# Two-layer block (deformable attention, convolutional attention, experts): projection reordered, the experts' answers scattered where they are made

### Which function is being tuned?

```python
# x: (2, 64, 64, 256); everything float32
x = x + conv_attention(group_norm(x), ...)     # samples 9 points per group by bilinear gathers
t = x.reshape(2, 4096, 256)
h = layer_norm(t)
q, k, v = conv1d(h, Wq), conv1d(h, Wk), conv1d(h, Wv)      # 3 taps, 256 -> 256, plus biases
ctx = softmax(q k^T / sqrt(32)) v                          # 8 heads of 32
t = t + h + conv1d(ctx, Wo) + bo
g = layer_norm(t).reshape(8192, 256)                       # tokens
probs = softmax(g @ gate_w + gate_b); idx = argmax(probs); prb = max(probs)
pos = rank of the token among those of its expert; kept = pos < 1280
buf[idx, pos] = g                                          # 8 experts x 1280 rows
y = relu(buf @ w1 + b1) @ w2 + b2
t = t + nan_to_num(y[idx, pos] * prb * kept, posinf=1e4, neginf=-1e4)
```

### What was edited?

In the projection, h of all tiles is kept, the residual base is summed in two large operations behind the transposes' input, the steps go values, keys, queries, and the value tiles are turned, copied and stored within the key steps. The mixing stage stores t2 also to the output. In the routing stage each row of the experts' buffer gets 8 more values (probability and token number plus one, the rest zero). The experts' stage is written out for 8 experts without loops; ScalarE scales each answer tile, VectorE cleans it and adds it to rows of t2 that GpSimd fetched by token number, and GpSimd scatters the sum to the output; rows without a token get a number beyond the output and are dropped. The combining stage is gone. Left out below are the constants, the zero fill's size, and the bodies of the tensor program (unchanged but for the written-out loop) and of ScalarE's first two loops in the experts' stage; of the experts' stage only new and common lines stand here.

```diff
         bo = r.sb("bo", [P, C])
-        h = [r.sb(f"h{i}", [P, C]) for i in range(2)]
+        h = r.sb("h", [P, NT, C])
         hi = [r.sb(f"hi{i}", [P, QB], F32R) for i in range(2)]
...
         names = ("Wq", "Wk", "Wv")
-        STEPS = 6
+        KINDS = (2, 2, 1, 1, 0, 0)
+        STEPS = len(KINDS)
         EDGES = 4 - LEFT - RIGHT
...
             sp.dma_start(bo[:, :], d["bo"].to_broadcast([P, C])).then_inc(bo_in, 16)
-            for i, name in enumerate(names):
+            for i in (2, 1, 0):
                 for tap in range(3):
-                    sp.dma_start(w[:, i, tap, :, :], d[name][tap].rearrange("(h p) n -> p h n", p=P)).then_inc(consts, 16)
+                    sp.dma_start(w[:, i, tap, :, :], d[names[i]][tap].rearrange("(h p) n -> p h n", p=P)).then_inc(consts, 16)
             sp.dma_start(wb[:, :, :], d["bqkv"]).then_inc(consts, 16)
-            sa.sync(sp, pieces(0))
-            sp.wait_ge(base_made, OWN)
+            sa.sync(sp, pieces(1))
+            sp.wait_ge(base_made, 1)
             sp.dma_start(s["base"][b, OWN * c:OWN * c + OWN].rearrange("t p n -> p t n"), x[:, LEFT:LEFT + OWN, :])\
                 .then_inc(base_out, 16)
-            for k in range(4):
+            for k in range(2, STEPS):
+                kind, m = KINDS[k], k % 2
                 sa.sync(sp, pieces(k + 1))
-                sp.wait_ge(lo_made, k + 1)
-                m = k % 2
-                if k < 2:
+                sp.wait_ge(lo_made, k - 1)
+                if kind == 0:
                     dst = s["q"][b].rearrange("(h q) r n -> h q r n", q=QBS)[4 * m:4 * m + 4, c]
...
                     sp.dma_start(dst[:, j * HD:(j + 1) * HD, :], part[m][:, :].bitcast(F32)).then_inc(parts_out[m], 16)
-                if k >= 2:
+                if kind == 1:
                     sp.wait_ge(diff_lo_made, m + 1)
...
                         sp.dma_start(dst[:, j * HD:(j + 1) * HD, :], part[m][:, :].bitcast(F32)).then_inc(diff_out, 16)
-            for m in range(CH):
-                sa.sync(sp, pieces(STEPS))
-                sp.wait_ge(va_made, 2 * m + 2)
-                sp.dma_start(s["v"][b, 4 * m:4 * m + 4, :, c * OWN * (HD + 1):(c + 1) * OWN * (HD + 1)]
-                             .rearrange("h p n -> p h n"), va[m][:, :, :, :].rearrange("p h k n -> p h (k n)"))\
-                    .then_inc(va_out, 16)
+                    sp.wait_ge(va_made, 2 * m + 2)
+                    sp.dma_start(s["v"][b, 4 * m:4 * m + 4, :, c * OWN * (HD + 1):(c + 1) * OWN * (HD + 1)]
+                                 .rearrange("h p n -> p h n"), va[m][:, :, :, :].rearrange("p h k n -> p h (k n)"))\
+                        .then_inc(va_out, 16)
             sa.sync(sp, upto)
...
                 for half in range(CH):
-                    mm = pe.transpose(ps_v[j % 2][:, half * P:(half + 1) * P], h[j % 2][:, half * P:(half + 1) * P], keep.ident[:, :])
+                    mm = pe.transpose(ps_v[j % 2][:, half * P:(half + 1) * P], h[:, j, half * P:(half + 1) * P], keep.ident[:, :])
                 mm.then_inc(hT_mm, 1)
...
             for k in range(STEPS):
-                kind, m = divmod(k, 2)
+                kind, m = KINDS[k], k % 2
 
...
                     pe.wait_ge(act_got, k - 1)
-                    pe.wait_ge(lo_made, k - 1)
+                if k >= 4:
+                    pe.wait_ge(lo_made, k - 3)
                 for half in range(QB // CHUNK):
...
                 mm.then_inc(conv_mm, 1)
+                if kind == 1:
+                    for j in range(2):
+                        if m:
+                            pe.wait_ge(va_made, j + 1)
+                        for i in range(4):
+                            mm = pe.transpose(ps_v[j][:, i * P:(i + 1) * P], vT[m][:, (4 * j + i) * P:(4 * j + i + 1) * P],
+                                              keep.ident[:, :])
+                        mm.then_inc(vT_mm, 1)
                 sa.tensor(pe, pieces(k + 1))
-            for m in range(CH):
-                pe.wait_ge(act_got, 4 + m + 1)
-                for j in range(2):
-                    if 2 * m + j >= 2:
-                        pe.wait_ge(va_made, 2 * m + j - 1)
-                    for i in range(4):
-                        mm = pe.transpose(ps_v[j][:, i * P:(i + 1) * P], vT[m][:, (4 * j + i) * P:(4 * j + i + 1) * P],
-                                          keep.ident[:, :])
-                    mm.then_inc(vT_mm, 1)
             sa.tensor(pe, upto)
...
             for k in range(STEPS):
-                kind, m = divmod(k, 2)
+                kind, m = KINDS[k], k % 2
                 act.wait_ge(conv_mm, k + 1)
-                if kind == 1:
+                if kind == 0:
                     act.wait_ge(parts_out[m], 48)
...
             norm.dve(dve, x, 1e-5, {0: x_in[0], NT // 2: x_in[1]})
+            for j in range(NT):
+                dve.tensor_scalar(h[:, j, :], x[:, j, :], norm.mean[:, j:j + 1], norm.rstd[:, j:j + 1],
+                                  ALU.subtract, ALU.mult).then_inc(h_made, 1)
+            sa.vector(dve, pieces(0))
             dve.wait_ge(bo_in, 16)
-            own = 0
-            for j in range(NT):
-                xt = x[:, j, :]
-                if j >= 2:
-                    dve.wait_ge(hT_mm, j - 1)
-                dve.tensor_scalar(h[j % 2][:, :], xt, norm.mean[:, j:j + 1], norm.rstd[:, j:j + 1],
-                                  ALU.subtract, ALU.mult).then_inc(h_made, 1)
-                if LEFT <= j < LEFT + OWN:
-                    dve.wait_ge(h_made, j + 1)
-                    t = Tally(dve, norm.chain, norm.steps + own)
-                    t.link(dve.tensor_tensor(xt, xt, h[j % 2][:, :], ALU.add))
-                    dve.tensor_tensor(xt, xt, bo[:, :], ALU.add).then_inc(base_made, 1)
-                    own += 1
-            sa.vector(dve, pieces(0))
-            for k in range(4):
-                kind, m = divmod(k, 2)
+            dve.wait_ge(h_made, NT)
+            own = x[:, LEFT:LEFT + OWN, :]
+            t = Tally(dve, norm.chain, norm.steps)
+            t.link(dve.tensor_tensor(own, own, h[:, LEFT:LEFT + OWN, :], ALU.add))
+            dve.tensor_tensor(own, own, bo[:, :].unsqueeze(1).to_broadcast([P, OWN, C]), ALU.add).then_inc(base_made, 1)
+            sa.vector(dve, pieces(2))
+            for k in range(2, STEPS):
+                kind, m = KINDS[k], k % 2
                 dve.wait_ge(act_got, k + 1)
...
                                              in1=later[:, :], op0=ALU.add, op1=ALU.subtract).then_inc(diff_made, 1)
-                if kind == 1:
+                else:
                     dve.wait_ge(parts_out[m], 48)
...
                         .then_inc(diff_lo_made, 1)
+                    dve.wait_ge(edges, EDGES)
+                    for j in range(2):
+                        dve.wait_ge(vT_mm, 2 * m + j + 1)
+                        dve.tensor_copy(va[m][:, :, 4 * j:4 * j + 4, 0:HD].rearrange("p h k n -> p k h n"),
+                                        ps_v[j][:, :].rearrange("p (k h n) -> p k h n", k=4, h=4)).then_inc(va_made, 1)
                 sa.vector(dve, pieces(k + 1))
-            sa.vector(dve, pieces(STEPS))
-            for m in range(CH):
-                for j in range(2):
-                    dve.wait_ge(vT_mm, 2 * m + j + 1)
-                    dve.tensor_copy(va[m][:, :, 4 * j:4 * j + 4, 0:HD].rearrange("p h k n -> p k h n"),
-                                    ps_v[j][:, :].rearrange("p (k h n) -> p k h n", k=4, h=4)).then_inc(va_made, 1)
             sa.vector(dve, upto)
...
             sp.dma_start(s["t2"][b].rearrange("t p n -> p t n"), x[:, :, :]).then_inc(t_out, 16)
+            sp.dma_start(out[b].rearrange("(t p) n -> p t n", p=P), x[:, :, :]).then_inc(t_out, 16)
             with sp.Fori(0, TURNS) as i:
...
                         .then_inc(h_out[u], 16)
-            sp.wait_ge(t_out, 16)
+            sp.wait_ge(t_out, 32)
             for u in range(SLOTS):
...
         ALL = B * TILES
-        h = r.sb("h", [P, ALL, C])
+        h = r.sb("h", [P, ALL, ROW])
         upper, ones = r.sb("upper", [P, P]), r.sb("ones", [P, P])
...
         to_row = r.sb("to_row", [P, ALL], U32)
+        number = r.sb("number", [P, ALL])
         ps_rank, ps_each = r.ps("ps_rank", [P, 512]), r.ps("ps_each", [P, 512])
...
             gate = keep.gate[:, :, :]
-            dve.wait_ge(consts, 64)
+            t.link(dve.memset(h[:, :, C:], 0.0))
+            dve.wait_ge(consts, 80)
             t.link(dve.tensor_reduce(top[:, :], gate, AX_X, ALU.max))
...
             t.link(dve.tensor_scalar(kept[:, :], place[:, :], float(CAP), None, ALU.is_lt))
-            tt(keep.answer_w[:, :], prob[:, :], kept[:, :], ALU.mult)
+            t.link(dve.tensor_copy(h[:, :, C], prob[:, :]))
+            t.link(dve.tensor_copy(h[:, :, C + 1], number[:, :]))
 
...
             tt(row[:, :], expert[:, :], place[:, :], ALU.add)
-            t.link(dve.tensor_copy(keep.answer_row[:, :], row[:, :]))
```

(189 more changed lines are left out.)

94 lines of the change are left out of this document (5 added, 89 removed).

### What does the profiler show before the change?

How to read it: one execution, slowest core, us unless ns; L and a number is a source line. 1 busy time by engine, 2 the same in 40 slices (tenths; PEclk the granted TensorE clock), 3 DMA queues, 4 the chain that set the end, 5 groups by cost and what they waited for, 6 DMA issues and landing times. The chain is left out here.

```text
span 10177.7 us, 94519 instructions
## 1 busy us (share of the span) xinstructions
PE 7458.0 (73%) x30870; PEld 4058.6 (40%) x30870; DVE 5262.8 (52%) x9576; ACT 3731.9 (37%) x5426; POOL 5092.0 (50%) x4768
## 2 busy tenths in 40 slices
PE   7623325754893799879999687968997999764894
PEld 3611212453442344434444344434443444332663
DVE  7555554564564566656666456646633666321003
ACT  2100001311561366526666244625662555400221
POOL 1078776677676677767777676767500000002003
PEclk9866667877896799979999898989997999876997
DMA  3854335675543555455454555545413111232223
GB/s 130 307 143 107 101 113 164 201 263 192 150 140 116 156 151 142 137 156 150 133 145 136 163 154 159 143 151 148 118 39 101 42 46 38 49 101 98 76 67 109
DMA packets 681109, 1331.69 MB, mean 131 GB/s; under 512 B 173351, under 2 KB 418108, under 8 KB 665504
## 3 DMA queue, kind: packets, MB, share of 16 engines
q0 software_dynamic: 229632, 631.22, 22.1%
q1 hardware_dynamic: 432608, 619.58, 19.9%
q10 hardware_dynamic: 18432, 75.51, 1.8%
HBM read 1018.55 MB, written 307.68 MB: 130 GB/s over the span
## 5 line engine op out<-in xcount | busy, mean ns | idle before, releaser
L660 POOL DMA_INDIRECT sa_slot<-s_table,sa_rec x4608 | 4900.7, 1064 | 2364.1 <-issue 1417.7
L1668 DVE CUSTOM_DVE_ANT_0 a_above<-a_late,a_above 128x512 f32<-128x512 f32 x1600 | 1102.2, 689 | 1437.5 <-PE a_late L1520 1326.8
L1600 ACT ACTIVATE a_p<-a_s 128x1024 f32<-128x1024 f32 x1600 | 1628.2, 1020 | 120.5 <-PE a_s L1558 118.7
L1575 PE MATMUL a_ctx<-a_p,a_v 128*64 128x512 f32 x6400 | 1560.5, 608 | 82.2 <-issue 81.8
L1609 ACT ACTIVATE a_above<-a_diff 128x512 f32<-128x512 f32 x1600 | 957.8, 599 | 1754.7 <-PE a_diff L1508 1496.0
L815 PE MATMUL sa_sums<-keep_ident,sa_vals 128*128 128x128 f32 x4608 | 683.7, 299 | 775.2 <-DVE sa_vals L758 775.2
L1558 PE MATMUL a_s<-a_q,a_k 98*128 98x512 f32 x3200 | 1043.7, 410 | 0.0
L706 DVE TENSOR_TENSOR sa_slot<-sa_slot,sa_q 128x1152 f32<-128x1152 f32 x512 | 693.4, 1354 | 628.4 <-DMA sa_slot<-s_table,sa_rec 628.2
L815 PEld LDWEIGHTS sa_sums<-keep_ident,sa_vals 128*128 128x128 f32 x4608 | 613.2, 156 | 864.2 <-DVE sa_vals L758 791.3
L1508 PE MATMUL a_diff<-a_kd,a_q 96*128 96x512 f32 x1600 | 721.0, 451 | 303.7 <-DMA a_q<-s_q 261.3
L1520 PE MATMUL a_late<-a_k,a_q 96*128 96x512 f32 x1600 | 811.7, 507 | 149.4 <-DVE a_pair_max L1668 147.4
(11 more groups left out here) (272 smaller groups left out, 7973.0 us busy)
## 6 DMA issues: line engine op xcount, KB each, us to landing
sa_slot<-s_table,sa_rec POOLq DMA_INDIRECT x4608, 3.3
s_table<-t_rows ACTq DMA_DIRECT2D x64, 1024.0 KB, 7.5
a_q<-s_q SPq DMA_DIRECT2D x160, 384.0 KB, 4.4
s_part<-a_o SPq DMA_DIRECT2D x160, 256.0 KB, 2.4
t_qwin<-s_dwq SPq DMA_DIRECT2D x64, 512.0 KB, 7.2
t_kvwin<-s_dwkv SPq DMA_DIRECT2D x64, 386.0 KB, 9.2
a_kd<-s_kd SPq DMA_DIRECT2D x128, 192.0 KB, 4.9
a_o<-s_part SPq DMA_DIRECT2D x96, 256.0 KB, 2.9
```

The lines of the kernel that those rows point to most:

```text
L660: pool.indirect_dma_start(out=self.slot[g][:, k, :, :, :].rearrange("p c a n -> p (c a n)"), out_offset=None, in_=self.s["table"][n // TIL ...
L1575: mm = pe.matmul(self.ps_ctx[i * 2 * HD:(i + 1) * 2 * HD, :], self.v_and_ones(run.head, kb), self.p[slot % P_SLOTS][:, i * CHUNK:(i + 1) * ...
L1600: act.activation(self.p[slot % P_SLOTS][:, :], self.ps_s[slot % 2], ACT.Exp, scale=float(HD) ** -0.5).then_inc(self.exped, 1)
L1668: dve.tensor_tensor_reduce(above, self.ps_late, above, 1.0, LOWEST, ALU.add, ALU.max, self.pair_max[:, t, j:j + 1]).then_inc(self.late_got, 1)
```

### What were the times without the change?

| what | before |
|---|---|
| median time of three runs | 10183.41 us |
| profiled execution: time / span | 10179.44 us / 10177.7 us |
| PE busy | 7458.0 us (73%) |
| DVE busy | 5262.8 us (52%) |
| ACT busy | 3731.9 us (37%) |
| POOL (GpSimd) busy | 5092.0 us (50%) |
| POOL, 4608 gathers of the sampling (L660) | 4900.7 us, 1064 ns each |
| POOL, 64 gathers of the combining stage (L2499) | 95.7 us, 1496 ns each |
| mean granted TensorE clock | 0.861 |

### What did the forecast say?

The serial end after the experts, and GpSimd's sampling pace in the projections, were taken as limits; 128 - 7 - 20 + 70 = 171 us less gave 10012 us, range 9945 to 10080.

### Faster or slower?

New time over old: 1.0027, so close to no change.

| what | before | after |
|---|---|---|
| median time | 10173.28 us | 10203.45 us |
| range, 15 runs each | 10163.24 to 10188.19 | 10191.15 to 10219.21 |
| ratio after / before | | 1.0027, 95% interval 1.0019 to 1.0035 |
| span of the profiled execution | 10177.7 us | 10208.0 us |
| PE / DVE / ACT / POOL busy | 7458.0 / 5262.8 / 3731.9 / 5092.0 us | 7469.0 / 5326.9 / 3744.5 / 5176.7 us |

A forecast was written before the change was run, and what follows sets the result against it.

The forecast's parts named there:

- the projections save 70 us: Eight projection stages: faster transposes and value tiles turned early save 12 us each, part lost to sampling; 70 us in all.
- The combining stage goes, 128 us less at the end, 7 us back in the experts: Kernel's end: 17 us remain instead of 144.6; ScalarE's scaling after each expert's last tile costs TensorE about 1 us.
- The mixing stages cost 20 us more: Mixing stages: each writes 4.2 MB more ahead of its h stores, 10 us of delay each, 20 us.
- the transposes of h: Projection stages: with all h kept, 1.24 us a tile becomes some 0.75, saving 4 us a stage.
- the turning of value tiles: Projection stages: turning value tiles early takes transposes, copies and the v store off the end, about 8 us.
- GpSimd paces the sampling: Projection stages: GpSimd hardly pauses but at barriers, so part of 12 us per stage is lost where sampling limits.
- The strongest way to slower: Experts and projections: missed TensorE cadence plus 20 us stalls per projection eat the gain, 10230 us; slower had chance 0.02.
- Its other half: Experts, in the way to slower: GpSimd's transfers and ScalarE's detour make DVE miss TensorE's 3.45 us cadence by 2 us in 80 tiles.

### Why was the prediction wrong?

The forecast was 10012 us with a range of 9945 to 10080; measured were 10203.45 us, against 10173.28 before (ratio 1.0027, that is within 0.3%, to which a chance of 0.03 was given; faster had 0.95). The step that failed is "the projections save 70 us": the eight projection stages took 134.7 us more. The main cause is this: each of them ends when its stores have drained, these stores run at 105 GB/s on four of the sixteen DMA engines (DMA share 0.26) and need some 85 us from the first one on (the last stage, without sampling), and the new order puts two steps (values) with nothing to store yet ahead of them. In the last stage the first store moved from 35.6 to 52.3 us into the stage and the stage grew from 120.8 to 138.1 us; all eight grew by 134.7 us in sum. With the order put back and all else of the change kept, the kernel took 10056.13 us; with the order kept and the same stores cut by head, so that they ran at 196 to 281 GB/s in the last stage, it took 9922.68 us. With both it took 9913.55 us.

Point by point:

- **The combining stage goes, 128 us less at the end, 7 us back in the experts.** Right for the end: from the last bias add to the end of the span it is 16.7 us, 17 were forecast, 144.6 before. The give-back was mis-sized: it is 14.7 us, not 7. From the first load of the experts to the last bias add it is 612.0 us before and 626.8 after. The forecast counted ScalarE's detour alone, and that costs some 4.5 us: the kernel with the queries first again and all else of the change kept took 616.5 us here, with TensorE's matmul times as before. The other 10 us are falls of TensorE's clock, which the forecast did not have (told below). Net 113.2 us instead of 121.
- **The mixing stages cost 20 us more.** The mechanism was right, the h stores wait behind 4.2 MB more in each: a wait of 11.9 us in the first stage where 3.3 us were before. Both together grew by 14.4 us. With the change's other parts but the old projection the kernel took 10077.23 us, 1.1% under before: this term and the one above it, 101 us in the forecast, are sound in sum.
- **The projections save 70 us.** This step failed, and in its sign. Two gains were counted rightly: the transposes of h went from 1.24 us a tile to 0.6, and the turning of value tiles left the end. The second could gain nothing: before, the value tiles were ready at 7801.9 us, and their stores were issued at 7818.1, behind the key stores. The forecast took the end of the stage for the work behind the last matmul, "about 8 us" of transposes, copies and one store. In the timeline before, the last stage's last matmul of the projection ends near 7798.7 us and the next stage begins at 7834.3; between them stand five store issues of 2.4 to 4.8 us each for keys computed long before, and the value stores last. A stage that runs 36 us past its last matmul with hardly an engine at work is waiting for its stores. What counts in such a stage is when the first store starts and how fast they drain, and the change moved the first one 17 us back.
- **GpSimd paces the sampling, so part of a projection's gain would be lost.** In neither of the two kernels was it the brake: behind the sixth stage's barrier it stood 46.5 us before and 57.1 us after, waiting for the stores. But it is the next limit. With the stores cut by head, its gathers ran until 9 to 11 us before the end of the first four projection stages, where the last store had been issued 21 to 37 us before it, and these became only 19 to 31 us shorter, the other four 44 to 47 us. What a projection stage lost or gained passed in full to the total: the attention stages and all else between the projections took 6169.0 us before and 6167.0 after, and 6161 us where, with the stores cut by head, the projection stages became 284 us shorter in sum.
- **The strongest way to slower** named the right place, "q stored last stalls ScalarE and the sampling behind the key stores by 20 us in each projection", at a chance of 0.02. The size was nearly right, 17 us per stage, and that is luck, for the mechanism was not: with tiles of its own for the queries, and no wait of ScalarE or VectorE for the key stores, the kernel took 10204.71 us, no less. Its other half, that VectorE's cleaning misses TensorE's cadence, did not come: ten answer tiles follow one another every 3.45 us as before, and the scatters take 1.0 us each, not the 2.7 us of a gather in the rows of before.

Why four engines: the destination of these stores is a pattern of 4 heads by 32 rows by 1024 numbers. The Trainium skill, "DMA: Bandwidth & Descriptors", section "Why a DMA increments its semaphore by 16 and not by 1", says that a transfer is given the largest number of engines, up to 16, that divides the outermost dimension of both of its patterns: 128 partitions and 4 heads give 4, and 32 partitions and 32 rows, with the stores cut by head, give 16. The traces agree: the share is 0.26 (4 of 16 is 0.25) with the stores whole and 0.69 to 0.94 with them cut.

Left open: why the kept h saved 12.7 us instead of 33 in the eight stages with queries first, since the part behind the first store grew in the stages with sampling; and why that part is shorter there with the new order (36.4 us in sum).

### What carries over to other kernels?

Before reordering a stage, compare its last matmul with its last store: where it runs on for tens of microseconds with no engine busy, its stores and their rate set its length, and a step with nothing to store must not go ahead of the first store. A DMA share that stays at one low value (here 0.26) over many stretches, with store issues of 5 us and more, was here the sign that each transfer used a part of the engines; cutting the transfers so that 32 rows stand outermost in place of 4 heads gave 281 us, more than all that the change set out to gain. Then look for the next limit: in four of the eight stages it was GpSimd's gathers. The longest wait of a compute engine for a store may be only the shadow of slow stores: removing it changed nothing.

### What did the runs show of the hardware?

- A store of 512 KB whose destination's outer dimension is 4 moves at 105 GB/s with 0.26 of the DMA engines busy, beside TensorE at full clock or at half; the same bytes in four stores of 128 KB to the same places (64 KB for the key differences) move at 196 to 281 GB/s. The first three stores of a chain are issued in 0.5 to 1.8 us, the later ones mostly in 2 to 5 us, the time that 256 to 512 KB take at 105 GB/s (2.5 to 5.0 us): the issue waits for what lies ahead.
- TensorE's granted clock fell at some of the seams between experts (where the transposes of the next expert's rows follow the last answer tile). At the first one TensorE was 3.46 of 5 us busy, with 0.96 us idle while ScalarE scaled an answer tile and copied the first turned tiles; it was then granted 0.50 (1.2 GHz) for some 5 us. Busy time by stretch, after, at the first seam:

```profile
9650.00:9655.00 5.00, 5.00 (x24) 4.41 (x24) 3.87 (x11) 0.51 (x1) 0.97 (x1) 1.00 0.15 52
9655.00:9660.00 5.00, 3.46 (x20) 2.16 (x19) 4.08 (x13) 3.05 (x9) 1.78 (x2) 0.94 0.42 111
9660.00:9665.00 5.00, 4.53 (x9) 2.05 (x9) 2.31 (x7) 0.77 (x2) 2.41 (x3) 0.50 1.06 394
```

Before, at the same seam, with the idle time 0.26 us instead of 0.96, it kept 1.00 (2.4 GHz):

```profile
9510.00:9515.00 5.00, 3.61 (x22) 2.07 (x20) 0.42 (x1) 3.32 (x10) 0.00 (x0) 1.00 0.66 212
9515.00:9520.00 5.00, 5.00 (x14) 2.66 (x15) 0.00 (x0) 1.85 (x3) 0.00 (x0) 1.00 1.02 298
```

The idle time alone does not decide it. All seven seams of the changed kernel have the same 0.96 us idle, and the clock fell at the first, fourth and seventh (0.51 and 0.54 in the 5 us behind the last two) and kept 1.00 at the others. An expert took 78.1 us across a seam with a fall and 75.3 us across one without. In the kernel with the queries first again, whose experts' stage is the same, it fell at none of the seven (here the stretch behind the first seam):

```profile
9510.00:9515.00 5.00, 5.00 (x15) 2.60 (x14) 1.01 (x3) 1.85 (x3) 1.96 (x2) 1.00 1.06 393
```

There the first matrix product of the experts took 277.1 us in sum, just as before, against 286.3 in the changed kernel, and an expert took 75.3 us where it took 74.7 before: 0.63 us for the detour at each seam, 4.4 us in all. The remaining 10 of the 14.7 us are the clock: three falls of 2.8 us, and the first expert's start (granted 0.68 in its first 6 us before and 0.50 after). What decides whether the clock falls at a seam is open.
